# The product (a − 1)/|a| of the own weights on GpSimd instead of VectorE, in an eight-core kernel with two layers over one adjacency matrix

## The chip, the cores and the metric

The kernel runs on all eight cores of one Trainium2 chip, and no core talks to another. The metric is the device time of the slowest core, in microseconds (us). The kernel before took 446.31 us, the median of 3 runs between 446.22 and 446.44 us.

## What is computed

The input is a 4096×4096 matrix `adj` (f32), node features `x` (4096×128), a vector of 4096 eigenvalues, a time, and the weights `W` and `B` of a linear layer. Two layers follow each other, each with a layer norm ahead of it and a sum onto `x` behind it:

```
h = relu(layernorm(x))
x = x + adj @ (exp(-evals * t)[:, None] * (adj.T @ h))

h = relu(layernorm(x))
msg = h @ W + B
sens = exp(-(1/adj - 1)**2 / 0.5)
weights = where(adj < 1, sens, 0)
x = x + weights @ msg
```

The second layer needs, for each element a of the matrix, (1/a − 1)² = ((a − 1)/|a|)². Its factor (a − 1)/|a| is what the change is about; its sign also tells whether a < 1.

## The kernel before, in words

Each core owns 512 rows of the result, and works on the whole matrix with its rows and columns turned so that its own rows come first. The work is a list of 272 **units** (`stream`, `UNITS`). A unit is a tile of 128 rows by 1024 columns (`UNIT`) of the matrix:

- SPECTRUM units sum adj.T @ h, in four segments of 1024 columns, with 32 tiles each (units up to number 139, `H_END`, with some DIFFUSE units between).
- DIFFUSE units sum adj @ s, in eight chunks of 512 result rows, 16 groups each. Chunk 0 is the core's own; its 16 groups of 1024 columns are kept in the tensor `own`, and are not loaded a second time.
- MESSAGE units sum weights @ msg over the own rows, two for each chunk of nodes.

The products are to be as exact as f32. For most units ("split" ones) the tile is cut in two parts: ScalarE copies it to a rounded tile `hi` (L653, five buffers), and VectorE subtracts that from the tile and puts the rest into one of three slots (L786). The slots are one buffer `lo_slot` and the unused ends of two other tensors, so the profile names them `lo_slot`, `s_hi` and `s_lo`, later `lo_slot`, `node_hi` and `node_lo`. TensorE makes six products of 512 columns for each such unit: four with `hi` (L862, L863), two with the rest (L868). "Whole" units (L855) are multiplied in f32 as they are and need neither ScalarE nor VectorE. SP loads the tiles into ten buffers `raw`; it waits for the subtraction of the unit that used the buffer before.

The order of the work is written out by hand: each engine walks over the units, and tables give at which unit it does what besides. For the own weights it is `WEIGHT_AT`, one entry for each of the 16 groups, with steps at fixed lags in units (`WEIGHT_LAGS`): mag at 0 (VectorE, L768, |a| into one of two lanes of `work`), ln at 4 and inv at 5 (ScalarE, L639 and L642, together 1/|a| in the lane), z at 7 (VectorE, L774, (a − 1) times the lane, back into `own`), sq at 11 and exp at 12 (ScalarE, L646 and L649), mask at 14 (VectorE, L780). Groups follow each other at 12 units or more. On each engine the steps stand ahead of the unit's own copy or subtraction:

```python
WEIGHT_LAGS = {"mag": 0, "ln": 4, "inv": 5, "z": 7, "sq": 11, "exp": 12, "mask": 14}
```

An engine does its instructions in order, so a step that waits holds up what stands behind it. GpSimd fills a few constants at the start, and does nothing afterwards.

Of the kernel before, what the change touches and what calls it, by code (L numbers as in the profile page):

```python
# [11 lines left out]
ALU = mybir.AluOpType  # L12
# [23 lines left out]
GROUPS = TILES // PIECES  # L36
# [60 lines left out]
OWN_AT = [AT[DIFFUSE, 0, g] for g in range(GROUPS)]  # L97
# [19 lines left out]
def is_whole(u):  # L117
    kind = UNITS[u][0]
    return kind == MESSAGE or kind == SPECTRUM and UNITS[u][2] in WHOLE_TILES[UNITS[u][1]] or \
        kind == DIFFUSE and UNITS[u][2] in WHOLE_GROUPS  # L120
# [82 lines left out]
def weights_at():  # L203


    ended = [[("spec", f, SEG_END[f] + 4, SEG_END[f] + 14) for f in range(len(SEGMENTS))], []]
    found, start = [], 0
    for g in range(GROUPS):
        u = max(OWN_AT[g] + 4, start + WEIGHT_SPACE)
        while True:  # L210
            span = u + WEIGHT_LAGS["mask"]
            free = [k for k in range(LANES) if all(end < u or span < begin for _, _, begin, end in ended[k])]
            if free:
                break
            u += 1
        lane = free[-1]
        before = max((e for e in ended[lane] if e[3] < u), key=lambda e: e[3], default=None)
        ended[lane].append(("weights", g, u, span))
        found.append({step: u + lag for step, lag in WEIGHT_LAGS.items()} |
                     {"lane": lane, "before": before and before[:2]})  # L220
        start = u
    return found, ended
# [3 lines left out]
def here(at, step, u):  # L226

    return [n for n in range(len(at)) if at[n][step] == u]
# [6 lines left out]
WEIGHT_AT, IN_LANES = weights_at()  # L235
# [8 lines left out]
def build_program():  # L244
    nc = bass.Bass("TRN2", target_bir_lowering=False, dynamic_dma_scratch_size=256)
# [7 lines left out]
    out = nc.dram_tensor("out", [P, BLOCK, C], F32, kind="ExternalOutput").ap()  # L253
# [3 lines left out]
    def sb(name, shape, dtype=F32):  # L257
        return ctx.enter_context(nc.sbuf_tensor(name, shape, dtype))

    def sem(name):  # L260
        return ctx.enter_context(nc.semaphore(name))
# [4 lines left out]
    own = sb("own", [P, GROUPS, UNIT])  # L266
# [71 lines left out]
    msg_ready = sem("msg_ready")  # L338
    mag_done = sem("mag_done")
    ln_done = sem("ln_done")  # L340
    inv_done = sem("inv_done")
    z_done = sem("z_done")
    sq_done = sem("sq_done")
# [32 lines left out]
    def lane_of(g):  # L376

        lane = WEIGHT_AT[g]["lane"]
        return work[:, lane * UNIT:(lane + 1) * UNIT]
# [62 lines left out]
    def kept(n):  # L442

        _, f, i, q = UNITS[KEPT[n]]
        count = GROUPS // STRIPS
        rows_of = own[:, q * count:(q + 1) * count, :].rearrange("p g (t n) -> p (g t) n", t=PIECES)
        return rows_of[:, :, i * P:(i + 1) * P], \
            ps[:, keep_bank(n):keep_bank(n) + PIECES, :].rearrange("p b (t n) -> p (b t) n", n=P)
# [31 lines left out]
    def wait_lo(eng, u):  # L480
        eng.wait_ge(lo_done, NTH_SPLIT[u] + 1)

    def wait_split(eng, u):

        if is_whole(u):

            eng.wait_ge(unit_used, u + 1)
        else:

            wait_lo(eng, u)  # L490
# [11 lines left out]
    with ctx, nc.Block() as block:  # L502

        @block.sync
        def _(sp):
            for u in range(END):
                if u in X_LOADS:
                    c, count = X_LOADS[u]
                    at = c % 2 * BLOCK
                    sp.dma_start(x[:, c * BLOCK:(c + count) * BLOCK, :],  # L510
                                 x_in[c // 2, :, at:at + count * BLOCK, :]).then_inc(x_here[c], 16)
                if u == EVALS_AT:
                    for dst, src in ((ev_sb, evals), (t_sb, t_in)):
                        sp.dma_start(dst[:, :], src).then_inc(evals_here, 16)
                if u == W_AT:
                    for dst, src in ((w_sb, w_in), (b_sb, b_in)):
                        sp.dma_start(dst[:, :], src).then_inc(w_here, 16)
                kind = UNITS[u][0]
                if kind == MESSAGE:
                    continue  # L520
                if is_own(u):
                    continue
                n = NTH_LOADED[u]
                if n >= RAW:

                    before = LOADED[n - RAW]
                    wait_split(sp, before)
                    if before in KEPT:

                        sp.wait_ge(own_turned, KEPT.index(before) + 1)  # L530
                if kind == SPECTRUM:
                    src = adj_nat[UNITS[u][3], UNITS[u][2]]
                else:
                    src = adj_t[UNITS[u][1] - 1, UNITS[u][2]]
                sp.dma_start(raw_of(u), src).then_inc(raw_here[n % RAW], 16)

            for half in range(HALVES):
                sp.wait_ge(out_added, half + 1)
                sp.dma_start(tiles_of(out, half), tiles_of(x, half)).then_inc(out_stored, 16)
            sp.wait_ge(out_stored, 16 * HALVES)  # L540

        @block.gpsimd
        def _(pool):
            nc.gpsimd.memset(tiny_sb[:, :], R_TINY).then_inc(const_ready, 1)
            nc.gpsimd.memset(eps_sb[:, :], EPS).then_inc(const_ready, 1)
            nc.gpsimd.memset(ident[:, :], 0.0).then_inc(const_ready, 1)
            pool.wait_ge(const_ready, 3)
            nc.gpsimd.affine_select(out=ident[:, :], in_=ident[:, :], compare_op=ALU.not_equal, fill=1.0, base=0,
                                    pattern=[[-1, P]], channel_multiplier=1).then_inc(const_ready, 1)

        @block.scalar
        def _(act):
# [110 lines left out]
        def _(dve):  # L663
# [40 lines left out]
            for u in range(END + 1):  # L704
# [54 lines left out]
                for j in here(WEIGHT_AT, "mag", u):  # L759

                    wait_own(dve, j)
                    if WEIGHT_AT[j]["before"]:
# [3 lines left out]
                        else:  # L766
                            dve.wait_ge(weight_done, n + 1)
                    nc.vector.tensor_scalar(lane_of(j).bitcast(I32), own[:, j, :].bitcast(I32), SIGN_OFF, None,  # L768
                                            ALU.bitwise_and).then_inc(mag_done, 1)
                for j in here(WEIGHT_AT, "z", u):  # L770

                    dve.wait_ge(inv_done, j + 1)
                    wait_split(dve, OWN_AT[j])
                    nc.vector.scalar_tensor_tensor(out=own[:, j, :], in0=own[:, j, :], scalar=1.0,  # L774
                                                   in1=lane_of(j), op0=ALU.subtract,
                                                   op1=ALU.mult).then_inc(z_done, 1)
                for j in here(WEIGHT_AT, "mask", u):

                    dve.wait_ge(exp_done, j + 1)
# [1 line left out]
                                                   in1=lane_of(j), op0=ALU.is_lt,  # L781
                                                   op1=ALU.mult).then_inc(weight_done, 1)
# [14 lines left out]
        def _(pe):  # L797
# [14 lines left out]
            def unit(u):  # L812
# [54 lines left out]
                for bank, tile, i, _, stop in pieces(u):  # L867
                    last = nc.tensor.matmul(ps[:, bank, :], still_hi[:, tile, :], lo[:, i * BANK:(i + 1) * BANK],  # L868
                                            start=False, stop=stop)
# [80 lines left out]
```

## Time and profile before

| | |
|---|---|
| time, median of 3 runs | 446.31 us (446.22 to 446.44) |
| the profiled execution, its own time | 445.1 us |
| its span on the slowest core (core 1), first to last instruction | 443.5 us |
| spans of the other cores | 439.0 to 442.3 us |
| busy: TensorE, VectorE, ScalarE, GpSimd | 427.4, 361.2, 355.3, 0.8 us |
| mean granted clock of TensorE, all cores | 0.999 to 1.000 |

How to read it: times within the execution count from the first instruction of the core. Engines are PE (TensorE), DVE (VectorE), ACT (ScalarE), POOL (GpSimd) and SP (which issues the transfers). "Busy" is a union of spans; the records of matmuls overlap, so a PE that is busy all the time may still lose a little between two of them. L774 is line 774 of the kernel. Behind the sign "<-" a wait names what ended it.

### The profile page before, as it was taken

How to read it: one execution, taken by the hardware profiler on the slowest of the kernel's cores; microseconds unless marked ns; L12 is line 12 of the kernel's file. 1: busy time of each engine (PE TensorE's matmuls, PEld its weight loads, DVE VectorE, ACT ScalarE, POOL GpSimd, SP SyncE). 2: the span in 40 equal slices, each digit the busy share in tenths (PEclk: the TensorE clock that was granted, in tenths of full speed). 3: DMA queues.
4: the chain of work that ended last, by engine and by line, in shares of the span. 5: the costliest groups of instructions: out<-in, count | busy, mean ns of one | idle time of the engine just before them, and what ended most of it. 6: DMA issues, size and time to landing. Idle time of an engine off the chain costs nothing.

```text
span 443.5 us, 7467 instructions; the slowest of 8 cores (439.0 to 443.5 us)
## 1 busy us (share of the span) xinstructions
PE 427.4 (96%) x1898; PEld 331.8 (75%) x1898; DVE 361.2 (81%) x511; ACT 355.3 (80%) x448; POOL 0.8 (0%) x8
## 2 busy tenths in 40 slices
PE   1999999999999999999999999999999999999997
PEld 1545547778888878888887787878878787887886
DVE  1545646898899998999979999999999879798421
ACT  3555747789999989999998899998999989699220
POOL 0000000000000000000000000000000000000000
PEclk9999999999999999999999999999999999999999
DMA  7999999999999999999898969999999999993000
GB/s 207 324 309 345 316 337 331 337 322 335 327 313 337 328 321 316 303 330 343 292 300 280 302 244 304 320 342 323 340 321 330 346 338 313 336 328 154 1 1 24
DMA packets 36184, 128.82 MB, mean 290 GB/s; under 512 B 4272, under 2 KB 4784, under 8 KB 36144
## 3 DMA queue, kind: packets, MB, share of 16 engines
q1 hardware_dynamic: 36144, 128.35, 88.0%
q8 instruction: 17, 0.28, 0.3%
q14 instruction: 23, 0.19, 0.1%
HBM read 128.07 MB, written 0.26 MB: 289 GB/s over the span
## 4 chain that ended last, share of the span: by engine, by line
PE 83%; DMA 10%; DVE 3%; ACT 2%; issue 1%; DVEq 0%; SPq 0%; ACTq 0%
PE ps L868 21%; PE ps L862 20%; PE ps L863 20%; DMA raw<-adj_nat 9%; PE ps L855 8%; PE ps L840 6%; PE ps L883 3%; PE ps L800 2%; PE ps L912 2%; DMA x<-x_in 1%; ACT own L573 1%; ACT hi L653 1%; DVE lo_slot L786 1%; DVE own L774 0%; DVE node_hi L786 0%
## 5 line engine op out<-in xcount | busy, mean ns | idle before, releaser
L653 ACT ACTIVATE hi<-raw 128x1024 fp32r<-128x1024 f32 x212 | 217.4, 1051 | 38.5 <-DMA raw<-adj_nat 19.9
L862 PE MATMUL ps<-hi,s_hi 128*128 128x512 f32 x240 | 99.0, 413 | 0.0
L863 PE MATMUL ps<-hi,s_lo 128*128 128x512 f32 x240 | 93.7, 391 | 0.0
L786 DVE TENSOR_TENSOR lo_slot<-raw,hi 128x1024 fp32r<-128x1024 f32 x72 | 87.8, 1219 | 5.7 <-ACT hi L653 4.5
L862 PE MATMUL ps<-hi,node_hi 128*128 128x512 f32 x214 | 88.0, 411 | 0.6 <-ACT hi L653 0.6
L863 PE MATMUL ps<-hi,node_lo 128*128 128x512 f32 x214 | 83.5, 390 | 0.0
L863 PEld LDWEIGHTS ps<-hi,s_lo 128*128 128x128 f32 x240 | 45.2, 188 | 10.2 <-issue 1.7
L862 PEld LDWEIGHTS ps<-hi,s_hi 128*128 128x128 f32 x240 | 45.1, 188 | 10.2 <-issue 1.7
L862 PEld LDWEIGHTS ps<-hi,node_hi 128*128 128x128 f32 x214 | 40.2, 188 | 13.5 <-issue 6.0
L786 DVE TENSOR_TENSOR node_lo<-raw,hi 128x1024 fp32r<-128x1024 f32 x35 | 42.7, 1219 | 9.1 <-PE ps L868 7.7
L786 DVE TENSOR_TENSOR s_hi<-raw,hi 128x1024 fp32r<-128x1024 f32 x34 | 41.5, 1221 | 9.0 <-ACT hi L653 8.4
L786 DVE TENSOR_TENSOR s_lo<-raw,hi 128x1024 fp32r<-128x1024 f32 x35 | 42.7, 1221 | 6.0 <-ACT hi L653 3.8
L863 PEld LDWEIGHTS ps<-hi,node_lo 128*128 128x128 f32 x214 | 40.2, 188 | 9.3 <-issue 1.6
L786 DVE TENSOR_TENSOR node_hi<-raw,hi 128x1024 fp32r<-128x1024 f32 x36 | 43.8, 1216 | 2.3 <-PE ps L868 2.2
L855 PE MATMUL ps<-raw,own 128*128 128x512 f32 x84 | 39.8, 611 | 1.0 <-ACT own L573 1.0
L855 PEld LDWEIGHTS ps<-raw,own 128*128 128x128 f32 x84 | 16.1, 196 | 16.2 <-issue 15.3
L883 PE MATMUL ps<-ident,raw 128*128 128x128 f32 x128 | 17.5, 282 | 8.3 <-DMA raw<-adj_nat 8.3
L840 PE MATMUL ps<-own,x 128*128 128x256 f32 x112 | 25.2, 379 | 0.0
L883 PEld LDWEIGHTS ps<-ident,raw 128*128 128x128 f32 x128 | 15.6, 146 | 11.7 <-issue 10.2
L868 PE MATMUL ps<-lo_slot,node_hi 128*128 128x512 f32 x76 | 23.7, 393 | 0.7 <-DVE lo_slot L786 0.7
L868 PE MATMUL ps<-lo_slot,s_hi 128*128 128x512 f32 x76 | 23.6, 392 | 0.4 <-DVE lo_slot L786 0.4
L868 PE MATMUL ps<-node_hi,s_hi 128*128 128x512 f32 x74 | 23.1, 393 | 0.8 <-DVE node_hi L786 0.8
(78 smaller groups left out, 534.2 us busy)
## 6 DMA issues: line engine op xcount, KB each, us to landing
raw<-adj_nat SPq DMA_DIRECT2D x128, 512.0 KB, 10.5
raw<-adj_t SPq DMA_DIRECT2D x112, 512.0 KB, 7.8
x<-x_in SPq DMA_DIRECT2D x3, 512.0 KB, 14.1
x<-x_in SPq DMA_DIRECT2D x2, 256.0 KB, 5.9
out<-x SPq DMA_DIRECT2D x2, 128.0 KB, 1.7
w_sb<-w_in SPq DMA_DIRECT2D x1, 64.0 KB, 6.8
b_sb<-b_in SPq DMA_DIRECT2D x1, 64.0 KB, 9.2
ev_sb<-evals SPq DMA_DIRECT2D x1, 16.0 KB, 11.1
```

Of the source, the lines that this page charges most:

```text
L573: last = nc.scalar.activation(dst[:, i], src[:, i], func, bias=shift[:, p, i:i + 1], scale=rstd[:, p, i:i + 1])
L653: nc.scalar.activation(hi_of(u), source(u), ACT.Copy).then_inc(hi_done, 1)
L786: nc.vector.tensor_tensor(lo_of(u), source(u), hi_of(u).bitcast(F32), ALU.subtract).then_inc(lo_done, 1)
L800: last = nc.tensor.transpose(ps[:, dst, i * P:(i + 1) * P], src(i), ident[:, :])
L840: last = nc.tensor.matmul(ps[:, MESSAGE_BANKS[half], :BANK // HALVES], messages_of(a)[:, k, :], half_of(moving, half), start=(a, k) == (0, 0),
L855: last = nc.tensor.matmul(ps[:, bank, :], still, source(u)[:, i * BANK:(i + 1) * BANK], start=first, stop=stop)
L862: nc.tensor.matmul(ps[:, bank, :], still_hi[:, tile, :], moving, start=first, stop=False)
L863: nc.tensor.matmul(ps[:, bank, :], still_lo[:, tile, :], moving, start=False, stop=False)
L868: last = nc.tensor.matmul(ps[:, bank, :], still_hi[:, tile, :], lo[:, i * BANK:(i + 1) * BANK], start=False, stop=stop)
L883: last = nc.tensor.transpose(ps[:, keep_bank(n) + j // BLOCK, j % BLOCK * P:(j % BLOCK + 1) * P], raw_of(v)[:, j * P:(j + 1) * P], ident[: ...
L912: last = nc.tensor.matmul(ps[:, MSG_BANK, i * C:(i + 1) * C], rows[:, m % 2, i, :], w_sb[:, :], start=True, stop=True)
```

## The change

GpSimd makes z for all 16 groups, in two operations of 128×1024: first a − 1, written back to `own`, as soon as |a| has been read out of the group and its unit has been split; then, when 1/|a| is there, the product with the lane, also into `own`. VectorE's single operation goes. The table keeps its entry z at 7, but nobody reads it any more. ScalarE's step sq waits for the same semaphore, `z_done`, which now counts GpSimd's products. Line numbers behind the GpSimd block grow by 10, and behind the removed block by 3 (L786 becomes L789, L768 becomes L778, L780 becomes L783).

```diff
+    less_one = sem("less_one")
...
         def _(pool):
...
+            for j in range(GROUPS):
+
+                pool.wait_ge(mag_done, j + 1)
+                wait_split(pool, OWN_AT[j])
+                nc.gpsimd.tensor_scalar(own[:, j, :], own[:, j, :], -1.0, None, ALU.add).then_inc(less_one, 1)
+
+                pool.wait_ge(less_one, j + 1)
+                pool.wait_ge(inv_done, j + 1)
+                nc.gpsimd.tensor_tensor(own[:, j, :], own[:, j, :], lane_of(j), ALU.mult).then_inc(z_done, 1)
...
         def _(dve):
...
-                for j in here(WEIGHT_AT, "z", u):
-
-                    dve.wait_ge(inv_done, j + 1)
-                    wait_split(dve, OWN_AT[j])
-                    nc.vector.scalar_tensor_tensor(out=own[:, j, :], in0=own[:, j, :], scalar=1.0,
-                                                   in1=lane_of(j), op0=ALU.subtract,
-                                                   op1=ALU.mult).then_inc(z_done, 1)
```

On VectorE, in the third chunk behind the own one, around the step z of group 9, the order before is this (`own<-own,work` of L774 is z; L786 are the subtractions, L744 the sum onto x from PSUM, L670 and L680 the statistics of a layer norm):

```order
L786 TENSOR_TENSOR node_lo<-raw,hi 128x1024
L786 TENSOR_TENSOR lo_slot<-raw,hi 128x1024
L774 SCALAR_TENSOR_TENSOR own<-own,work 128x1024
L786 TENSOR_TENSOR node_hi<-raw,hi 128x1024
L744 TENSOR_TENSOR x<-x,ps 128x512
L786 TENSOR_TENSOR node_lo<-raw,hi 128x1024
L670 BN_STATS bn<-x 128x6 x4
```

and with the change:

```order
L789 TENSOR_TENSOR node_lo<-raw,hi 128x1024
L789 TENSOR_TENSOR lo_slot<-raw,hi 128x1024
L789 TENSOR_TENSOR node_hi<-raw,hi 128x1024
L754 TENSOR_TENSOR x<-x,ps 128x512
L789 TENSOR_TENSOR node_lo<-raw,hi 128x1024
L680 BN_STATS bn<-x 128x6 x4
```

Nothing but z has left VectorE's queue: all that stood behind it moves up by one place, and VectorE waits for `inv_done` nowhere any more.

On GpSimd the order before ends with the constants:

```order
L544 MEMSET tiny_sb 128x1
L545 MEMSET eps_sb 128x1
L546 MEMSET ident 128x128
L548 AFFINE_SELECT ident<-ident 128x128 [waits const_ready]
L502 UNCONDITIONAL_BRANCH
```

and with the change 32 operations follow them, of which the first four stand here with the semaphores that they wait for:

```order
L549 AFFINE_SELECT ident<-ident 128x128 [waits const_ready]
L555 TENSOR_SCALAR own<-own 128x1024 [waits mag_done,lo_done]
L559 TENSOR_TENSOR own<-own,work 128x1024 [waits less_one,inv_done]
L555 TENSOR_SCALAR own<-own 128x1024 [waits mag_done,lo_done]
L559 TENSOR_TENSOR own<-own,work 128x1024 [waits less_one,inv_done]
```

GpSimd has nothing else in its queue, so a group's first operation waits only for VectorE's mag and for the group before it.

## Rows read from the trace of the kernel before

**Rows 1.** The page, busy time of each engine, share of the span.
```profile
PE 427.4 (96%) x1898; PEld 331.8 (75%) x1898; DVE 361.2 (81%) x511; ACT 355.3 (80%) x448; POOL 0.8 (0%) x8
```
**Rows 2.** The chain that ended last, by engine.
```profile
PE 83%; DMA 10%; DVE 3%; ACT 2%; issue 1%; DVEq 0%; SPq 0%; ACTq 0%
```
**Rows 3.** PE's waits from 98 to 425 us: total, times, longest.
```profile
PE ps L868 <- DVE node_hi L786: 0.8, 2, 0.6
PE ps L868 <- DVE lo_slot L786: 0.4, 1, 0.4
```
**Rows 4.** The chain in order of time, around 234 us: start, us, what.
```profile
232.80 0.47 PE ps L868 x2
...
235.64 1.22 DVE own L774
236.86 1.15 DVE lo_slot L786
238.14 0.70 PE ps L868 x2
```
**Rows 5.** Eight windows: length, busy PE, PEld, DVE, ACT, POOL; clock; DMA share; GB/s.
```profile
98.30:121.22 22.92, 22.92 (x111) 19.13 (x110) 20.44 (x19) 22.42 (x24) 0.00 (x0) 1.00 1.00 327
121.22:164.30 43.08, 43.08 (x206) 35.65 (x205) 41.35 (x40) 40.99 (x47) 0.00 (x0) 1.00 1.00 325
164.30:188.86 24.56, 24.56 (x116) 20.14 (x115) 21.73 (x21) 21.01 (x23) 0.00 (x0) 1.00 1.01 311
188.86:223.62 34.76, 34.76 (x171) 29.00 (x170) 33.39 (x32) 34.01 (x37) 0.00 (x0) 1.00 0.96 325
223.62:248.26 24.64, 23.66 (x104) 18.38 (x103) 22.40 (x24) 21.69 (x24) 0.00 (x0) 1.00 0.87 275
248.26:336.88 88.62, 88.35 (x402) 70.49 (x401) 88.15 (x127) 83.11 (x103) 0.00 (x0) 1.00 0.95 316
336.88:391.74 54.86, 54.86 (x254) 44.67 (x253) 48.53 (x69) 47.16 (x59) 0.00 (x0) 1.00 1.00 331
391.74:425.00 33.26, 33.26 (x162) 27.49 (x161) 24.07 (x38) 20.79 (x30) 0.00 (x0) 1.00 0.36 126
```
**Rows 6.** DVE in order of time, around z of group 10.
```profile
311.85 1.22 DVE L774 SCALAR_TENSOR_TENSOR own<-own,work 128x1024 f32<-128x1024 f32 x1
312.98 1.22 DVE L786 TENSOR_TENSOR lo_slot<-raw,hi 128x1024 fp32r<-128x1024 f32 x1
```
**Rows 7.** Groups of DVE instructions: count, busy us, mean ns, idle before.
```profile
L780 DVE SCALAR_TENSOR_TENSOR own<-own,work 128x1024 f32<-128x1024 f32 x16 | 19.5, 1217 | 0.0
L768 DVE TENSOR_SCALAR work<-own 128x1024 int32<-128x1024 int32 x16 | 11.0, 686 | 0.0
L712 DVE COPY own<-ps 128x1024 f32<-128x1024 f32 x1 | 1.2, 1224 | 0.0
```
**Rows 8.** The subtractions L786 from 248.26 to 336.88 us: length, DVE busy.
```profile
248.26:336.88 88.62, 67.29 (x58) 1.00 0.95 316
```
**Rows 9.** Groups of POOL instructions, as in rows 7.
```profile
L548 POOL TENSOR_SCALAR_AFFINE_SELECT ident<-ident 128x128 f32<-128x128 f32 x1 | 0.3, 292 | 0.2 <-POOL ident L546 0.2
L546 POOL MEMSET ident<- 128x128 f32 x1 | 0.2, 204 | 0.0
L545 POOL MEMSET eps_sb<- 128x1 f32 x1 | 0.1, 98 | 0.0
```
**Rows 10.** ACT in order of time, ln, inv and sq of group 15.
```profile
396.13 1.14 ACT L639 ACTIVATE work<-work,tiny_sb 128x1024 f32<-128x1024 f32 x1
397.36 1.06 ACT L642 ACTIVATE work<-work 128x1024 f32<-128x1024 f32 x1
...
403.44 1.06 ACT L646 ACTIVATE work<-own 128x1024 f32<-128x1024 f32 x1 [0.21 <-DVE own L774]
```
**Rows 11.** ACT's waits from 98 to 425 us: total, times, longest.
```profile
ACT work L646 <- DVE own L774: 1.3, 3, 0.8
...
ACT hi L653 <- DMA raw<-adj_t: 0.2, 1, 0.2
```
**Rows 12.** The line L774 and its durations: min, median, max in ns.
```profile
L774 DVE SCALAR_TENSOR_TENSOR own<-own,work x16: 1193/1218/1222, 108.5 to 402.1; 128x1024 f32<-128x1024 f32 x16
```
**Rows 13.** PE in order of time: two units, from one unit's last products to the next's.
```profile
108.03 0.61 PE L868 MATMUL ps<-s_hi,node_hi 128*128 128x512 f32 x2
108.48 0.39 PE L862 MATMUL ps<-hi,node_hi 128*128 128x512 f32 x1
...
109.39 0.61 PE L868 MATMUL ps<-s_lo,node_hi 128*128 128x512 f32 x2
```

## The prediction

> **What bounds the kernel now.** I read the page first, then the chain, then PE's waits, then windows of VectorE. PE is busy for 96% of the span and DVE for 81% [rows 1], and 83% of the chain that ended last is PE [rows 2]. So PE is the bound as a whole; but z runs only from 108.5 to 402.1 us [rows 12], and the question is who is close behind PE there. Between 98 and 425 us, PE waits for DVE 1.2 us in all, in three places [rows 3]. One of them is around 234 us, where the chain leaves PE and runs through z itself (L774) and the subtraction behind it [rows 4].
>
> DVE's windows show how near that is. They are cut from one mag (L768) to another, so that each holds whole groups: groups 0; 1 and 2; 3; 4 and 5; 6; 7 to 11; 12 to 14; 15. Length minus busy time gives DVE's idle time: 2.48, 1.73, 2.83, 1.37, 2.24, 0.47, 6.33 and 9.19 us [rows 5]. The reader is to see the sixth: 88.62 us with five groups, in which DVE is busy for 88.15. DVE is there a second bound, just as full as PE. Whatever DVE loses there beyond 0.47 us, the kernel loses.
>
> **What is removed.** 16 operations of DVE. They start 1.13 us before what follows them (311.85 to 312.98) [rows 6], so 16 × 1.13 = 18.1 us of DVE's time go. Little of that was on the path. What PE can win back is the 1.2 us of its waits [rows 3], and 0.23 us at each of the three restarts (a pair of products takes 0.70 us behind the wait, against 0.47) [rows 4]: 1.2 + 3 × 0.23 = 1.9 us. ACT's three waits for z, 1.3 us in all [rows 11], lie in ACT's own slack and give nothing beside that.
>
> **What is added.** 32 operations of POOL with 1024 columns each, where POOL did nothing before. Their durations aren't in the trace; its nearest rows have 128 columns [rows 9]. A memset takes 98 ns for one column and 204 for 128, 0.83 ns a column, or 0.95 us for 1024. The affine_select reads one operand and takes 292 ns, (292 − 98)/127 = 1.53 ns a column, or 1.66 us for 1024. The addition of −1 reads one operand: between 0.95 and 1.66, and I take 1.3. The product reads two: at least 1.66, at most twice that, 3.32, and I take 2.5, the middle. A group then costs POOL 3.8 us (2.6 to 5.0). The Trainium skill (GPSIMD Engine Reference, section Performance versus the Vector engine) gives 4497 ns for a tensor_tensor of 2048 f32 columns; half of it is an estimate of 2.25 us for the product, and the forecast below would be 460.4 by it. No run here shows that yet.
>
> *Latency.* The addition can start when mag ends, and ACT's ln and inv follow mag, 1.14 + 1.06 = 2.2 us [rows 10]; so it is over when inv ends. The product then has the time from inv to sq. For group 15 that is from 397.36 + 1.06 = 398.42 to 403.44, 5.0 us [rows 10], with 3.32 as the product's upper end. So ACT waits at sq no longer than now, and the wait on `z_done` costs nothing; if the product took over 5 us, ACT would stand there, with the copies `hi` behind it. Nothing else is in POOL's queue, and it is idle for 13 us of each 16 to 24.
>
> *What DVE pays.* This is the term that decides. DVE's operations on one operand of SBUF take 686 ns for 1024 columns, those on two operands 1217, and the copy from PSUM 1224 [rows 7]. So DVE reads SBUF by two paths: with one operand it takes both and moves two columns at a time, with two operands it takes both again, one for each. Whether POOL reads by a path of its own or by one of those two, no row shows, since POOL and DVE never work at the same time before. The bounds are nothing and the whole of POOL's time. Nothing beside DVE disturbs it now: z takes 1193 to 1222 ns in all 16 places [rows 12], next to a working ACT and a full DMA share. Either a path is private, then, or it would be held for an instruction as a whole; a mixed price is the less likely.
>
> I take the shared path. Of DVE's 88.15 us in the sixth window, the subtractions make 67.29 [rows 8], and five masks and mags 5 × (1.22 + 0.69) = 9.5 [rows 7], together 87%. POOL's 3.8 us then take 0.87 × 3.8 = 3.3 us from DVE, and with z gone DVE is worse off by 3.3 − 1.13 = 2.17 us a group. Which of the two waits first doesn't matter where DVE never pauses: the path's time is taken from DVE in either case.
>
> Against the idle time of each window: groups 1 and 2 cost 4.34 − 1.73 = 2.6 us, groups 4 and 5 4.34 − 1.37 = 3.0, groups 7 to 11 10.85 − 0.47 = 10.4, groups 12 to 14 6.51 − 6.33 = 0.2, and groups 0, 3, 6 and 15 nothing. The sum is 16.1 us. Short blocks are hidden by DVE's lead: with three slots a subtraction may start when the unit three places ahead is done, PE needs it two units (1.36 us each) and four products (0.91) later [rows 13], and it takes 1.22, so DVE can be 2.4 us ahead. That hides one product of 2.5 us, but a lead that no idle time refills is gone after the first.
>
> SP's transfers are issued behind the subtractions, so they come later with DVE. ACT waits 0.2 us for a transfer in this whole stretch [rows 11]; ten buffers stand ahead, and a slower DVE and PE ask for data more slowly. I cost that at nothing.
>
> *Sum.* The profiled execution took 445.1 us and its span 443.5; the median of the runs is 446.31, 1.2 above it. I put the sum on the median: 446.3 + 16.1 = **462.4 us**. With the lower prices (2.6 us of POOL, 2.27 from DVE, 1.14 net) the same windows give 0.5 + 0.9 + 5.2 = 6.7, or 453.0. With the upper prices, and every microsecond charged (5.0 of POOL, 3.85 net), they give 40.3, or 486.6.
>
> The Trainium skill (SBUF — State Buffer, section Who interferes with whom) says that a DVE instruction with two SBUF inputs contends with a GpSimd instruction that reads SBUF, and that the one which comes second blocks until the first has finished. By that rule the sum above holds, 462.4; without it the kernel would be at the 444.4 of the first rival. The trace of before can't show it.
>
> **The rivals.**
> 1. *POOL reads by its own path*, or by one that DVE doesn't miss. The place is the sixth window: DVE gets 5 × 1.13 us of slack there, its waits ahead of PE go, and the gain is the 1.9 us from above: 444.4 us, faster. For it speaks DVE's even duration beside ACT and DMA; against it the two-column rate on one operand, which shows that DVE's second path is in use in almost every operation here. The point at which it decides: the kernel is slower by over 0.2% (0.9 us, about what a measurement of it can tell from no change) once 5 × (loss − 1.13) − 0.47 is over 0.9, at a loss of 1.40 us a group, or 42% of the 3.3.
> 2. *The two engines take turns within an instruction*, so that DVE loses a part of POOL's time. At half, 1.65 us a group, the net is 0.52, and only groups 7 to 11 pay: 2.6 − 0.5 = 2.1 us, 448.4. For it: two rates on one path need not add up fully. Against it: no DVE operation shows such a mixture now.
> 3. *The change doesn't do what it says*: z comes too late, because POOL's product takes over 5 us, and ACT stands at sq ahead of its copies. Each microsecond beyond costs up to 16 us over all the groups. Against it: the upper bound of 3.32. That is the far end of the forecast's case, and I give it no time of its own.
>
> **How the numbers follow.** The shared path in full, 453.0 and upwards: 0.60, of which 0.05 above 480. Shared in part: 0.20, of which 0.18 slower by over 0.2% and 0.02 below that. A path of its own: 0.20, of which 0.14 show the gain and 0.06 a smaller one, since the three waits may come back elsewhere. Without any view on the path, a loss spread evenly from none to all of the 3.3 us would already give 58% for slower; that a whole instruction is the likelier unit puts the rest on it. So faster 0.14, same 0.08, slower 0.78. The range leaves out the clear gain (0.14) and the times above 480 (0.05): 445.5 to 480. The forecast's own case reaches from 453.0 to 486.6.
>
> **What would show it.** In the profile after: DVE's subtractions, 1.22 us now, longer wherever a POOL operation runs beside them, by up to its whole length; POOL busy for some 60 us, with products of 2 to 3.3 us, or longer where it is POOL that is held up; new waits of PE at the subtraction (L871 instead of L868), densest between 250 and 340 us; ACT without waits at sq. I am wrong if the subtractions keep their 1.22 us beside POOL: then the time falls to about 444. If they are stretched but PE doesn't wait, the idle time or the lead was larger than I read. If ACT waits at sq for over 1.3 us, the product's latency was the step I missed.

## The result and the profile after

The kernel with the change takes **465.12 us** (median of 4 runs, 462.30 to 467.15), the one before 446.26 (4 runs, 446.00 to 446.44): a ratio of 1.0409, interval 1.0377 to 1.0442. It is slower, by 18.9 us between the medians. The profiled execution took 464.58 us, its slowest core (core 0) 462.8.

The page's busy line and the chain by engine, both of core 0; they answer to [rows 1] and [rows 2]:

```profile
PE 433.8 (94%) x1898; PEld 333.6 (72%) x1898; DVE 382.0 (83%) x495; ACT 356.1 (77%) x448; POOL 127.3 (27%) x40
PE 59%; DMA 12%; DVE 12%; issue 7%; ACT 5%; POOL 4%; DVEq 0%; ACTq 0%; SPq 0%; POOLq 0%
```

DVE has 16 operations fewer (495 for 511) and is busy for 20.8 us longer. POOL shows 127.3 us, twice what the prediction named. At their shortest (2.77 and 2.39 us, below) its 32 operations make 82.6 us; in most of the rest, some 44 us, they are held up. In the chain PE falls from 83% to 59%; DVE goes from 3% to 12%, ACT from 2% to 5%, and POOL comes in with 4%.

Span and granted clock of two cores:

```profile
core 0: 462.8 us, clock 0.989
core 1: 458.1 us, clock 0.996
```

The other six take 458.7 to 461.8 us at 0.995 or 0.996. The median of the eight spans went from 442.1 to 459.1 us, by 17.0; the slowest core, which sets the time, went from 443.5 to 462.8, by 19.3. Core 1 was the core of [rows 5], so its windows are set against those, cut again from one mag to the next named one (columns as there):

```profile
95.63:118.53 22.90, 22.90 (x110) 19.11 (x110) 21.42 (x19) 22.61 (x24) 6.19 (x2) 1.00 1.00 327
118.53:163.73 45.20, 43.61 (x205) 35.28 (x205) 44.66 (x38) 41.17 (x47) 16.68 (x4) 1.00 1.01 328
163.73:188.38 24.65, 24.65 (x116) 20.07 (x115) 22.65 (x20) 21.01 (x23) 6.70 (x2) 1.00 0.93 286
188.38:226.43 38.05, 35.77 (x171) 28.69 (x170) 37.09 (x31) 34.58 (x37) 12.72 (x4) 1.00 0.93 304
226.43:251.94 25.51, 23.23 (x102) 17.90 (x101) 24.31 (x23) 21.36 (x24) 6.07 (x2) 1.00 0.88 278
251.94:351.01 99.07, 92.19 (x409) 72.61 (x408) 96.40 (x123) 85.11 (x106) 36.95 (x10) 0.98 0.90 292
351.01:406.35 55.34, 54.23 (x249) 43.56 (x248) 52.36 (x65) 45.55 (x57) 23.92 (x6) 1.00 0.98 319
406.35:439.61 33.26, 33.26 (x162) 27.49 (x161) 25.00 (x39) 20.67 (x30) 6.79 (x2) 1.00 0.36 118
```

Length against length, the eight stretches grew by 0.0, 2.1, 0.1, 3.3, 0.9, 10.5, 0.5 and 0.0 us, 17.3 in all. The prediction had 0, 2.6, 0, 3.0, 0, 10.4, 0.2 and 0, 16.1 in all. Core 1's span grew by 14.6 us only, because its first mag came at 95.63 us in place of 98.30, 2.7 us earlier: a difference ahead of the change's first operation.

What makes up the 17.3 us stands in PE's waits, core 1 from 95 to 445 us (total, times, longest; against [rows 3]):

```profile
PE ps L871 <- DVE node_hi L789: 4.1, 4, 1.7
PE ps L871 <- DVE node_lo L789: 3.8, 3, 2.9
PE ps L871 <- DVE lo_slot L789: 2.9, 4, 1.5
PE ps L871 <- DVE s_lo L789: 2.5, 2, 1.7
PE ps L871 <- DVE s_hi L789: 0.7, 1, 0.7
```

14.0 us in 14 waits, all for the subtractions. With 0.23 us for each restart (3.2), and (1 − 0.996) × 458.1 = 1.8 us for the lower clock, less the 1.9 us that PE lost before, this makes 17.1. That is an estimate: the lower clock counts in full only where PE is the bound.

**Why the subtractions are late** is in DVE's order of time, core 0, group 8 (start, us, what):

```profile
274.05 0.69 DVE L778 TENSOR_SCALAR work<-own 128x1024 int32<-128x1024 int32 x1
274.66 1.22 DVE L789 TENSOR_TENSOR node_hi<-raw,hi 128x1024 fp32r<-128x1024 f32 x1
275.80 2.06 DVE L789 TENSOR_TENSOR node_lo<-raw,hi 128x1024 fp32r<-128x1024 f32 x1
277.78 1.21 DVE L783 SCALAR_TENSOR_TENSOR own<-own,work 128x1024 f32<-128x1024 f32 x1
278.91 1.21 DVE L789 TENSOR_TENSOR lo_slot<-raw,hi 128x1024 fp32r<-128x1024 f32 x1
280.05 3.41 DVE L789 TENSOR_TENSOR node_hi<-raw,hi 128x1024 fp32r<-128x1024 f32 x1
```

and in POOL's, same core (in brackets the wait before it, and what ended it):

```profile
189.48 14.97 POOL L555 TENSOR_SCALAR own<-own 128x1024 f32<-128x1024 f32 x1 [14.67 <-DVE work L778]
204.66 2.39 POOL L559 TENSOR_TENSOR own<-own,work 128x1024 f32<-128x1024 f32 x1 [0.21 <-POOL own L555]
274.96 3.54 POOL L555 TENSOR_SCALAR own<-own 128x1024 f32<-128x1024 f32 x1 [6.08 <-DVE work L778]
279.04 3.33 POOL L559 TENSOR_TENSOR own<-own,work 128x1024 f32<-128x1024 f32 x1 [0.53 <-ACT work L652]
316.99 2.77 POOL L555 TENSOR_SCALAR own<-own 128x1024 f32<-128x1024 f32 x1 [14.74 <-DVE work L778]
```

One subtraction beside the addition takes 2.06 us, 0.84 over its 1.22; one beside the product takes 3.41, 2.2 over. Where it is busy, DVE pays 0.84 + 2.2 = 3.04 us a group. The subtraction at 278.91 keeps its length, and the product that starts beside it takes 3.33 us, 0.94 over its shortest: there POOL stood. The mask at 277.78 keeps its 1.21 too, though the addition's record reaches to 278.50. The last row is the shortest addition, 2.77 us. DVE stood idle for its first 0.89 us, and the subtraction that then ran beside it kept its length:

```profile
317.88 1.23 DVE L789 TENSOR_TENSOR node_lo<-raw,hi 128x1024 fp32r<-128x1024 f32 x1 [1.12 <-PE ps L871]
```

So the addition lasts 2.77 us by itself, and what it takes from DVE is some 0.84 us at the beginning of them; the rest of its record costs DVE nothing.

The first of POOL's rows is the surprise: the addition of group 4 is there for 15.0 us. Eleven two-operand operations of DVE (nine of 1024 columns, two of 512) passed it at full speed. The first operation that it slowed, by 0.74 us, started 1.23 us behind the one before, not the usual 1.13:

```profile
200.60 1.21 DVE L789 TENSOR_TENSOR s_lo<-raw,hi 128x1024 fp32r<-128x1024 f32 x1
201.83 1.96 DVE L789 TENSOR_TENSOR lo_slot<-raw,hi 128x1024 fp32r<-128x1024 f32 x1
```

So it got in at a gap of 0.1 us in DVE's order. That is no rule: the addition of group 8 got in without one. POOL's two lines over all groups of core 0 (min, median, max in ns; first and last start):

```profile
L559 POOL TENSOR_TENSOR own<-own,work x16: 2389/2720/3349, 101.9 to 418.0; 128x1024 f32<-128x1024 f32 x16
L555 POOL TENSOR_SCALAR own<-own x16: 2773/3549/14967, 96.4 to 412.1; 128x1024 f32<-128x1024 f32 x16
```

No product lasts longer than 3.5 us on any core. Additions do: 8.1 us in groups 2 and 12 and 9.2 us in group 7 on every core, 15.0 in group 4 on core 0 alone. Group 4's late product made ACT stand at sq, in ACT's order of time and its waits (core 0; against [rows 10, 11]):

```profile
207.14 1.06 ACT L656 ACTIVATE work<-own 128x1024 f32<-128x1024 f32 x1 [6.89 <-POOL own L559]
...
ACT work L656 <- POOL own L559: 9.3, 2, 6.9
```

The copies `hi` behind sq came late, and PE waited 2.6 us for one of them. Cores 1 to 7 have 2.4 to 4.0 us of such waits, none of which reached PE.

PE's order of time on core 0 shows the clock:

```profile
300.21 0.39 PE L866 MATMUL ps<-hi,s_lo 128*128 128x512 f32 x1
303.48 1.19 PE L871 MATMUL ps<-node_lo,s_hi 128*128 128x512 f32 x2 [2.88 <-DVE node_lo L789]
304.46 0.63 PE L865 MATMUL ps<-hi,s_hi 128*128 128x512 f32 x1
304.89 0.63 PE L866 MATMUL ps<-hi,s_lo 128*128 128x512 f32 x1
```

and two windows of the same core (columns as in [rows 5]):

```profile
301.00:306.00 5.00, 2.52 (x6) 2.07 (x7) 5.00 (x6) 2.31 (x4) 1.25 (x1) 0.66 0.89 314
306.00:311.00 5.00, 5.00 (x18) 3.90 (x18) 3.30 (x4) 3.59 (x7) 0.00 (x0) 0.65 0.97 291
```

PE stood for 2.88 us, and the same matmul then took 0.63 us in place of 0.39. The granted clock was 0.66 and 0.65 in two stretches of 5 us, between the two levels (1.2 and 2.4 GHz), in the second with PE busy throughout; in the next 5 us it was 1.00 again.

### The profile page after: what moved, and what is told of

Its sections match the earlier page's. It is cut to its first block, busy times and chain, and to the rows that moved or that the text cites. A ratio compares the mean times of both kernels' runs of the same rounds, so it can differ in the third digit from the quotient of the medians.

```text
span 462.8 us, 7515 instructions; the slowest of 8 cores (458.1 to 462.8 us)
## 1 busy us (share of the span) xinstructions
PE 433.8 (94%) x1898; PEld 333.6 (72%) x1898; DVE 382.0 (83%) x495; ACT 356.1 (77%) x448; POOL 127.3 (27%) x40
## 4 chain that ended last, share of the span: by engine, by line
PE 59%; DMA 12%; DVE 12%; issue 7%; ACT 5%; POOL 4%; DVEq 0%; ACTq 0%; SPq 0%; POOLq 0%
PE ps L871 15%; PE ps L865 13%; PE ps L866 13%; DMA raw<-adj_nat 12%; PE ps L858 7%; PE ps L843 6%; POOL own L555 3%; ACT hi L663 3%; DVE lo_slot L789 3%; PE ps L886 2%; DVE node_lo L789 2%; DVE s_lo L789 2%; PE ps L803 2%; DVE s_hi L789 1%; PE ps L915 1%
## 5 line engine op out<-in xcount | busy, mean ns | idle before, releaser
L555 POOL TENSOR_SCALAR own<-own 128x1024 f32<-128x1024 f32 x16 | 81.5, 5097 | 267.9 <-DVE work L778 267.9
L789 DVE TENSOR_TENSOR lo_slot<-raw,hi 128x1024 fp32r<-128x1024 f32 x72 | 94.6, 1314 | 6.6 <-ACT hi L663 4.5
L865 PE MATMUL ps<-hi,node_hi 128*128 128x512 f32 x214 | 89.2, 417 | 2.6 <-ACT hi L663 2.6
L789 DVE TENSOR_TENSOR node_lo<-raw,hi 128x1024 fp32r<-128x1024 f32 x35 | 51.8, 1479 | 7.5 <-PE ps L871 6.1
L789 DVE TENSOR_TENSOR s_hi<-raw,hi 128x1024 fp32r<-128x1024 f32 x34 | 46.5, 1366 | 11.2 <-ACT hi L663 10.7
L866 PEld LDWEIGHTS ps<-hi,s_lo 128*128 128x128 f32 x240 | 45.7, 191 | 10.4 <-issue 1.7
L559 POOL TENSOR_TENSOR own<-own,work 128x1024 f32<-128x1024 f32 x16 | 45.0, 2811 | 25.0 <-ACT work L652 23.6
L789 DVE TENSOR_TENSOR node_hi<-raw,hi 128x1024 fp32r<-128x1024 f32 x36 | 49.4, 1373 | 2.5 <-PE ps L871 2.4
L789 DVE TENSOR_TENSOR s_lo<-raw,hi 128x1024 fp32r<-128x1024 f32 x35 | 46.8, 1337 | 4.9 <-ACT hi L663 3.5
L858 PEld LDWEIGHTS ps<-raw,own 128*128 128x128 f32 x84 | 16.1, 197 | 14.8 <-issue 14.0
L871 PE MATMUL ps<-node_lo,s_hi 128*128 128x512 f32 x72 | 23.1, 402 | 3.8 <-DVE node_lo L789 3.8
```

The costliest lines, as they stand in the source:

```text
L555: nc.gpsimd.tensor_scalar(own[:, j, :], own[:, j, :], -1.0, None, ALU.add).then_inc(less_one, 1)
L559: nc.gpsimd.tensor_tensor(own[:, j, :], own[:, j, :], lane_of(j), ALU.mult).then_inc(z_done, 1)
L789: nc.vector.tensor_tensor(lo_of(u), source(u), hi_of(u).bitcast(F32), ALU.subtract).then_inc(lo_done, 1)
L858: last = nc.tensor.matmul(ps[:, bank, :], still, source(u)[:, i * BANK:(i + 1) * BANK], start=first, stop=stop)
L865: nc.tensor.matmul(ps[:, bank, :], still_hi[:, tile, :], moving, start=first, stop=False)
L866: nc.tensor.matmul(ps[:, bank, :], still_lo[:, tile, :], moving, start=False, stop=False)
```

## The experiments

Each time is compared, as a ratio, with runs of the kernel before on the same chip (445.68 us for the first four experiments, 447.05 for the others).

**1. z made by no engine** (edit to the kernel before). ScalarE squares 1/|a| − 1 itself, and the mask compares a with 1; a is never negative here. The two lines change, z's block goes:

```diff
-  nc.scalar.activation(lane_of(j), own[:, j, :], ACT.Square).then_inc(sq_done, 1)
+  nc.scalar.activation(lane_of(j), lane_of(j), ACT.Square, bias=m1_sb[:, :]).then_inc(sq_done, 1)
...
-  nc.vector.scalar_tensor_tensor(out=own[:, j, :], in0=own[:, j, :], scalar=0.0,
+  nc.vector.scalar_tensor_tensor(out=own[:, j, :], in0=own[:, j, :], scalar=1.0,
```

> The operation z is made by no engine: ScalarE squares 1/|a| - 1 directly out of the lane (a bias of -1), and the mask on VectorE compares a with 1. This differs from the reference's formula for negative elements alone, of which the input has none. GpSimd is idle as before. Theory 1 (the shared read path): with VectorE relieved of 16 operations and no GpSimd beside it, PE's waits for it between 98 and 425 us go, and the time is 444.4 us, the end of the range that the prediction gave for a path of GpSimd's own. Rival (PE's waits come from ScalarE's copies as much as from VectorE): the time stays at 446.3.

Measured: 443.99 us, ratio 0.9967 (0.9951 to 0.9983). The stretch of groups 7 to 11 (core 2, columns as in [rows 5]):

```profile
248.00:337.00 89.00, 87.95 (x400) 69.78 (x399) 81.80 (x119) 81.43 (x101) 0.00 (x0) 1.00 0.98 318
```

DVE has 7.2 us of slack where it had 0.47, and the kernel gains some 1.5 us, within the bound of 1.9. The forecast that PE's waits for DVE go came true in part: 0.6 to 1.2 us a core stay, of 1.1 to 2.4 before. The kernel is faster than both others, than the one before by 0.3%.

**2. The first experiment with POOL reading beside it.** Two operations of POOL a group are added, at the times of the change's two. Only the mask waits for them:

```diff
...
+  nc.gpsimd.tensor_scalar(own[:, j, :], own[:, j, :], 0.5, None, ALU.mult).then_inc(less_one, 1)
+  pool.wait_ge(less_one, j + 1)
+  pool.wait_ge(inv_done, j + 1)
+  nc.gpsimd.tensor_tensor(own[:, j, :], own[:, j, :], own[:, j, :], ALU.add).then_inc(z_done, 1)
```

> As the kernel without z, and GpSimd does two operations of 1024 columns on each group of own as in the change, at the same places (a times 0.5, then the sum of that with itself, so that own is as it was), but ScalarE waits for neither; only the mask does, three units behind sq. Theory 1 (VectorE loses the time that GpSimd reads, 0.84 us for an operation on one operand and 2.2 for one on two): nearly the whole loss of the change is back, 458 to 464 us, with subtractions of 2.06 and 3.4 us, and no wait of ScalarE for GpSimd. Theory 2 (the loss is z's lateness: ScalarE stands at sq, and the copies behind it come late): 444 to 447 us.

**3. The first experiment with POOL only writing.** 64 memsets of 128×512 into a buffer that is not in use yet, eight a group for groups 0 to 7:

```diff
+  for ready in (mag_done, inv_done):
+      pool.wait_ge(ready, j + 1)
+      for i in range(4):
...
+          nc.gpsimd.memset(own_msg[:, :, :], 1.0).then_inc(filled, 1)
```

> As the kernel without z, and GpSimd fills a tile that is not in use yet with ones, 4 times 512 columns behind mag and 4 times behind inv of groups 0 to 7: it writes and reads nothing, for some 2 us at each place. Theory 1 (only GpSimd's reads take a path from VectorE): the time of the kernel without z, 444.4 us, and all subtractions at 1.22 us. Rival (any work of GpSimd in SBUF holds VectorE up): subtractions of 2 to 3 us beside it, and 448 to 451 us, the share of groups 0 to 7.

Measured: 457.60 us with the reads (1.0278, 1.0258 to 1.0299), 443.45 with the writes (0.9958, 0.9940 to 0.9976). The largest group of subtractions (shortest, median and longest in ns), first with the reads:

```profile
L790 DVE TENSOR_TENSOR lo_slot<-raw,hi x72: 1207/1217/2914, 32.8 to 426.8; 128x1024 fp32r<-128x1024 f32 x72
```

then with the writes:

```profile
L794 DVE TENSOR_TENSOR lo_slot<-raw,hi x72: 1207/1220/1227, 33.4 to 412.7; 128x1024 fp32r<-128x1024 f32 x72
```

Beside 33.7 us of memsets no subtraction is longer than 1.23 us. POOL's reads take DVE's time, though only the mask waits for their results, with no such wait on record, and ACT waits for POOL nowhere; memsets, which only write, take none. The reads bring back 2.8% for the change's 4.1%, and no subtraction takes the 3.4 us of the forecast: the sum of `own` with itself lasts 1.92 us at least, not 2.39, and takes at most 2.91 − 1.22 = 1.7 us from DVE, not 2.2. The Trainium skill (SBUF — State Buffer, section Who interferes with whom) says just that: a DVE instruction with two SBUF inputs contends with a GpSimd instruction that reads SBUF, and not with one that only writes it.

**4. The product in two halves** (edit to the change):

```diff
-  nc.gpsimd.tensor_tensor(own[:, j, :], own[:, j, :], lane_of(j), ALU.mult).then_inc(z_done, 1)
+  for half in range(HALVES):
+      at = slice(half * BANK, (half + 1) * BANK)
+      last = nc.gpsimd.tensor_tensor(own[:, j, at], own[:, j, at], lane_of(j)[:, at], ALU.mult)
+  last.then_inc(z_done, 1)
```

> The change, with GpSimd's product made in two operations of 512 columns. Theory 1 (throughput: what counts is the sum of the time that VectorE loses in stretches where it has no idle time): the same 465 us within 2, as two blocks of some 1.1 us follow each other. Rival (what counts is a single block that is longer than VectorE's lead of 2.4 us): subtractions of at most 2.4 us, most of PE's waits gone, 450 to 456 us.

Measured: 459.97 us, 1.0331 (1.0309 to 1.0353), between the two forecasts, so neither holds. DVE in order of time:

```profile
278.50 2.31 DVE L792 TENSOR_TENSOR node_hi<-raw,hi 128x1024 fp32r<-128x1024 f32 x1
280.73 1.23 DVE L699 SCALAR_TENSOR_TENSOR newton<-mv,rstd 128x4 f32<-128x4 f32 x1
```

Each half holds one operation of DVE, by 1.09 and 1.08 us; the second is a tiny one that takes 0.15 us otherwise. The sum is 2.2 as before: what DVE loses doesn't change. PE's waits fell from 14.3 to 12.0 us on core 5, and the granted clock was 0.999 or 1.000 on seven cores. Which part of the 0.8% that this saves is the shorter waits and which the clock, this run doesn't tell apart.

**5. Only the addition on POOL**; VectorE makes the product, in one operation, at z's old place:

```diff
+  dve.wait_ge(less_one, j + 1)
+  nc.vector.tensor_tensor(own[:, j, :], own[:, j, :], lane_of(j), ALU.mult).then_inc(z_done, 1)
```

> GpSimd makes only a - 1; the product with the lane is again one operation of VectorE, 1.13 us as z was. Theory 1 (VectorE loses 0.84 us for the addition's one read, though the addition itself lasts 2.8 us): a group costs VectorE 0.84 us more than before, against the idle time of the windows 5 x 0.84 - 0.47 = 3.7 us in groups 7 to 11 and 0.3 in groups 4 and 5, so 449 to 451 us. Rival (VectorE loses all of the addition's 2.8 us): a net of 2.8, 13 us in groups 7 to 11 alone, over 460 us.

Measured: 452.23 us, 1.0110 (1.0082 to 1.0139). DVE and POOL in order of time:

```profile
271.44 3.55 POOL L555 TENSOR_SCALAR own<-own 128x1024 f32<-128x1024 f32 x1 [10.13 <-DVE work L774]
...
272.27 2.06 DVE L790 TENSOR_TENSOR node_lo<-raw,hi 128x1024 fp32r<-128x1024 f32 x1
```

It costs 4.9 us, just over the 449 to 451 of the theory and far from the rival's 460. By itself 0.84 us a group over groups 7 to 11 gives 5 × 0.84 − 0.47 = 3.7. The loss is not that price alone, though. In group 7 the addition lasts 10.4 us, and VectorE, whose own product now needs it, stands for it (core 3):

```profile
257.20 1.23 DVE L780 TENSOR_TENSOR own<-own,work 128x1024 f32<-128x1024 f32 x1 [2.74 <-POOL own L555]
```

Every core has this wait of 2.7 us, core 2 a second one. So the run excludes a loss of 2.8 us a group; it doesn't measure the 0.84.

**6. Only the product on POOL**; VectorE subtracts 1 right behind mag:

```diff
+  dve.wait_ge(mag_done, j + 1)
+  wait_split(dve, OWN_AT[j])
+  nc.vector.tensor_scalar(own[:, j, :], own[:, j, :], -1.0, None, ALU.add).then_inc(less_one, 1)
```

> VectorE makes a - 1 itself right behind mag, one operand at two columns a cycle (0.60 us), and GpSimd makes only the product. Theory 1 (the product takes 2.2 us from VectorE): the net is 0.60 + 2.2 - 1.13 = 1.67 us a group, 7.9 us in groups 7 to 11, 2.0 in 4 and 5, 1.6 in 1 and 2, so 456 to 460 us with the clock's part; no wait of ScalarE at sq over 1 us, since no addition is held up. Rival (the addition, held up for 5 to 12 us, makes the greater part): 450 us or less.

Measured: 467.18 us, 1.0447 (1.0409 to 1.0486). The forecast of 456 to 460 missed. VectorE's subtraction takes 0.69 us:

```profile
L778 DVE TENSOR_SCALAR own<-own x16: 693/694/696, 98.3 to 412.8; 128x1024 f32<-128x1024 f32 x16
```

but it starts behind a wait for mag, in group 8:

```profile
274.00 0.69 DVE L774 TENSOR_SCALAR work<-own 128x1024 int32<-128x1024 int32 x1
274.87 0.69 DVE L778 TENSOR_SCALAR own<-own 128x1024 f32<-128x1024 f32 x1 [0.17 <-DVE work L774]
275.48 1.22 DVE L788 TENSOR_TENSOR node_hi<-raw,hi 128x1024 fp32r<-128x1024 f32 x1
```

From the first start to the third are 1.48 us, where mag alone needs 0.61 (274.05 to 274.66 in the change). So the subtraction and its wait for mag cost 0.87. With the product's 2.2 and less z's 1.13, DVE loses 0.87 + 2.2 − 1.13 = 1.94 us a group, as in the change (3.04 − 1.13 = 1.91). The forecast had 0.60 in place of the 0.87, without the wait. In this kernel no addition is on POOL to be held up, and ACT waits for POOL nowhere; still it is as slow as the change. So it is DVE's time, and not a late z, that carries the loss. Its full size isn't explained: by the idle times of the windows 1.94 us a group gives 13.9 us, and the kernel loses 20.

**7. Only groups 7 to 11 on POOL**, z of the others on VectorE as before:

```diff
-  for j in range(GROUPS):
+  for j in range(7, 12):
...
+  if 7 <= j < 12:
+      continue
```

> GpSimd makes z of groups 7 to 11 only; VectorE makes the other eleven as before. Theory 1 (what counts is the stretch from 248 to 337 us, where VectorE had 0.47 us of idle time): 10 of the 16 us, so 455 to 459 us, with PE's waits in that stretch alone. Rival (each group costs about the same, wherever it lies): five sixteenths of the 18 us, 452 us.

Measured: 455.72 us, 1.0203 (1.0164 to 1.0241), 9.1 us. PE's waits (core 3):

```profile
PE ps L879 <- DVE node_hi L797: 3.7, 3, 1.7
PE ps L879 <- DVE node_lo L797: 3.0, 2, 2.9
PE ps L879 <- DVE lo_slot L797: 1.6, 3, 0.6
```

7.3 us of them lie in that stretch. Five groups of sixteen carry half of the loss (9.1 of 18.3 us), within the 455 to 459 that was expected. That is more than an even share, 5.7 us, and less than the two thirds that the windows had (10.4 of 16.1).

**8. sq, exp and mask two units later** (edit to the change). The table's plan then also puts the mags of groups 1 to 3 and 7 to 15 up to two units elsewhere:

```diff
-WEIGHT_LAGS = {"mag": 0, "ln": 4, "inv": 5, "z": 7, "sq": 11, "exp": 12, "mask": 14}
+WEIGHT_LAGS = {"mag": 0, "ln": 4, "inv": 5, "z": 7, "sq": 13, "exp": 14, "mask": 16}
```

> The change, with sq, exp and mask two units later (lags 13, 14, 16), so that a late z finds ScalarE still at its copies. If ScalarE's stand at sq (4.0 us on most cores, 9.3 on the slowest) adds to the loss, as a second term beside VectorE's: 460 to 463 us, and ScalarE's waits for GpSimd near zero. Rival (the stand is hidden, as ScalarE has slack of its own): 464 to 466 us.

Measured: 461.47 us, 1.0324 (1.0284 to 1.0365). Its slowest core:

```profile
core 4: 460.3 us, clock 0.999
```

The other seven take 456.7 to 458.7. One of them, core 2, has an addition of 15.0 us as well; with two units more ahead of sq ACT waits 4.8 us for it in place of 6.9, PE waits for no copy, and the core ends at 458.3. In the change, and on core 3 of the fourth experiment, the same 15.0 us cost PE 2.6 and 2.7 us of waiting for `hi`. PE's waits for the subtractions stay (14.3 us on core 4). So the held-up addition bears on why core 0 of the change is late, not on why all are. (Core 2, at 461.8 us there, has no such addition: its first mag came at 98.3 us, 2.7 later than core 1's.) The time lies within the forecast for ACT's stand as a second term, but the granted clock is 0.999 or 1.000 on all cores here, and some mags have moved; the run doesn't tell these apart.

## Why the prediction was right, and where it was off

*The bound and the place.* Right. DVE was full in groups 7 to 11, and these grew by 10.5 us for the 10.4 named; groups 1 and 2, 4 and 5 grew by 2.1 and 3.3 for 2.6 and 3.0. That 10.5 meets 10.4 so closely is partly luck: at the measured loss of DVE the windows give 9.1, and the stretch's clock of 0.98 is worth up to 0.02 × 99 = 2.0 us, a term that the sum didn't have. Experiments 1 and 7 agree with both halves of it: with z gone the kernel gains 1.5 us (bound 1.9), with POOL in groups 7 to 11 alone it loses 9.1.

*The shared path.* Right, as against a path of its own (444.4 us) and half sharing (448.4): experiments 2 and 3 show that it is POOL's reading that takes DVE's time.

*The sizes of the term.* Right in sum, wrong in its parts. The product was put at 2.5 us and takes 2.39 at least; the estimate of 2.25 from the Trainium skill (GPSIMD Engine Reference, section Performance versus the Vector engine) was nearly as close. It takes 2.2 us from DVE, nearly its whole length. The addition was put at 1.3 us with an upper bound of 1.66, and takes 2.77: the line through affine_select [rows 9] was no bound for it. But it takes only 0.84 us from DVE. The prediction's rule that a path is held for an instruction as a whole fails for it, and the two errors nearly cancel, which is luck: 3.04 us a group for 3.3, net 1.91 for 2.17. The Trainium skill (SBUF — State Buffer, section SBUF: two separate sides) says that whichever starts first gets the shared ports for the whole instruction. For the product the rows agree; for the addition they differ (0.84 of 2.77 us), and the measurement decides. At 1.91 the prediction's windows give 2.1 + 2.4 + 9.1 = 13.6 us; the 17.3 of core 1 are 3.7 more, of which the clock is worth up to 1.8 us. Another 0.9 us is in group 6, which was put at nothing: PE waited 2.3 us there (1.0 before), though the window's idle time of 2.24 us was more than the loss. So idle time elsewhere in the window didn't cover the late subtractions there.

*"ACT waits at sq no longer than now, and the wait on `z_done` costs nothing."* This step missed. It priced the product's length, which was right, and took for granted that the addition ends with inv; behind it stood the sentence that it doesn't matter which engine waits first. For DVE's time that is so. For the latency it isn't: ACT waited 2.4 to 9.3 us at sq on every core, over the 1.3 that the prediction named as its sign of being wrong, and on core 0 a held-up addition put one wait at 6.9 us, PE's at 2.6. With the lower clock (0.989 for core 1's 0.996, up to 3.2 us) this is enough for the 4.7 us by which core 0 ends after core 1. For the kernel as a whole the miss is small, as experiment 6, without a late addition, is as slow as the change; the sum's 462.4 is 2.7 us under the median.

*What stays open.* Why an addition is passed by many of DVE's operations in some groups, and a product never; whether the 0.66 stretch of clock follows from the wait of 2.88 us, which only stands ahead of it in the records; and why the losses, most of all in experiment 6, are larger than the windows give. None of these was isolated.

## What to carry to other kernels

GpSimd is no free engine beside a VectorE that reads two operands from SBUF: moving an operation of 1.13 us there took 3.04 us from VectorE wherever that was busy. Count what the two engines read together, stretch by stretch, and ask where VectorE has no idle time left, since a share of 81% hid a stretch at 99%. Look first for a form that needs the operation on no engine at all; here, with an input without negative elements, ScalarE's bias did it and gave 0.3%.

## What the runs showed of the hardware that was not expected

- POOL's addition of a constant (2.77 us at its shortest for 128×1024 f32, one operand) lasts longer than its product of two operands (2.39). Yet it takes only some 0.84 us from DVE, at its beginning; the product takes 2.2.
- An addition that finds DVE at work can last 9.2 or 15.0 us while up to eleven two-operand operations of DVE follow each other at full speed; no product was held up by as much as one of them (3.35 us at most on core 0, for 2.39).
- A DVE operation of 128×4 elements with two operands was held for 1.08 us by a product of 512 columns: being small didn't protect it.
- A wait for the engine's own instruction just before cost DVE 0.26 us (0.87 between the two starts, for 0.61 without a wait).
